# Picking three gathered columns of 25 on TensorE in two steps (run, then node in the run) instead of one column in one step

## The diff under test

The node index is taken apart as `run = index // 7` and `place = index % 7`, once, in the message stage, for the last three columns of every group. In the attention layers GpSimd gathers 22 columns. For each of the three others VectorE makes one one-hot over (partition, run), 14 runs of 7 nodes; for each run TensorE does three matmuls, one for each bf16 piece, of 504 columns (7 nodes x 72), all into one bank, so that PSUM holds the whole run with its pieces added; VectorE multiplies it by a mask over the 7 places and reduces it to one row. The one-hots have three buffers, one a column, and are made one group ahead, at the start of a group; the piece tables and the PSUM areas are laid out again to fit. The core of the diff (left out: declarations, the layout of memory, and the iota of the run numbers):

```diff
-FEW = G - 1
-SLICE = 14
-SLICES = NJ // SLICE
-HOTS = 3
+RUN = 7
+RUNS = NJ // RUN
+PICKS = 3
+FEW = G - PICKS
...
-CUT = 58
-PIECE_PARTS = slices((28, 28, 2, 28, 12))
+CUT = 56
+PIECE_PARTS = slices((28, 28, 28, 14))
...
+            act.dma_start(pick_src, m.src.rearrange("(p g t) -> p g t", p=P, t=G)[:, :, FEW:G]).then_inc(picks_in, 16)
...
-                nc.vector.tensor_scalar(m.node_of[:, :], m.node_ids[:, :], -float(E), None, ALU.add)
+                dve.wait_ge(picks_in, 16)
+                run, place = m.pick_run[:, :, :], pick_place
+                nc.vector.tensor_copy(m.run_of[:, :], m.run_ids[:, :])
+                nc.vector.tensor_copy(place, pick_src)
+                dve.drain()
+                nc.vector.tensor_scalar(run, place, 1.0 / RUN, 0.5 / RUN - 0.5, ALU.mult, ALU.add)
+                dve.drain()
+                nc.vector.tensor_scalar(run, run, ROUND, None, ALU.add)
+                dve.drain()
+                nc.vector.tensor_scalar(run, run, -ROUND, None, ALU.add)
+                dve.drain()
+                nc.vector.scalar_tensor_tensor(place, run, -float(RUN), place, ALU.mult, ALU.add)
+                dve.drain()
+                nc.vector.tensor_tensor(m.pick_mask[:, :, :].rearrange("p g (c r) -> p (g c) r", r=RUN),
+                                        along(place.rearrange("p g c -> p (g c)"), 2, RUN),
+                                        along(lanes[:, 0:RUN], 1, GROUPS * PICKS), ALU.is_equal)
...
                 sp.wait_ge(gathered[q % 2], 16 * FEW * (2 * i + q // 2 + 1))
-                sp.wait_ge(spread, 4 * i + q + 1)
...
-                nc.tensor.matmul(ps_lane, lane, m.ident[:, :], start=True, stop=True).then_inc(spread, 1)
-
-            def pick(k, g):
-                for b in range(SLICES):
-                    pe.wait_ge(hot_ready, SLICES * g + b + 1)
-                    for j in range(SLICE):
-                        node = b * SLICE + j
-                        done = nc.tensor.matmul(ps_rows[k].rearrange("p s c -> p (s c)"), hots[b % HOTS][:, j, :],
-                                                m.pieces(slice(node, node + 1)).rearrange("p j s c -> p (j s c)"),
-                                                start=node == 0, stop=node == NJ - 1)
-                    done.then_inc(hot_used, 1)
-
+                for c in range(PICKS):
+                    done = nc.tensor.matmul(ps_lane[:, c, :], lane[:, c, :], m.ident[:, :], start=True, stop=True)
+                done.then_inc(spread, 1)
+
+            def pick(g):
+                for c in range(PICKS):
+                    pe.wait_ge(hot_ready, PICKS * g + c + 1)
+                    for b in range(RUNS):
+                        pieces = m.pieces(slice(b * RUN, (b + 1) * RUN))
+                        for piece in range(PIECES):
+                            done = nc.tensor.matmul(ps_rows[c], hots[c][:, b, :], pieces[:, :, piece, :],
+                                                    start=b == 0 and piece == 0, stop=b == RUNS - 1 and piece == PIECES - 1)
+                    done.then_inc(picked, 1)
+
+            spread_lane(0)
             with pe.Fori(0, PAIRS) as i:
                 for k in range(2):
-                    spread_lane(2 * i + k)
-                    pick(k, 2 * i + k)
-            spread_lane(2 * PAIRS)
-            pick(0, 2 * PAIRS)
+                    spread_lane(2 * i + k + 1)
+                    pick(2 * i + k)
+            pick(2 * PAIRS)
...
             def make_hot(g):
                 dve.wait_ge(spread, g + 1)
-                for b in range(SLICES):
-                    dve.wait_ge(hot_used, SLICES * g + (b + 1 if b else HOTS))
-                    nc.vector.tensor_tensor(hots[b % HOTS], along(ps_lane, 1, SLICE),
-                                            along(m.node_of[:, b * SLICE:(b + 1) * SLICE], 2, P),
+                for c in range(PICKS):
+                    nc.vector.tensor_tensor(hots[c], along(ps_lane[:, c, :], 1, RUNS), along(m.run_of[:, :], 2, P),
                                             ALU.is_equal).then_inc(hot_ready, 1)
 
-            def body(q, g, i, ahead=True):
+            def take_picked(k, g):
+                for c in range(PICKS):
+                    dve.wait_ge(picked, PICKS * g + c + 1)
+                    mask = m.pick_mask[:, bass.ds(g, 1), c * RUN:(c + 1) * RUN].rearrange("p g r -> p (g r)")
+                    nc.vector.tensor_tensor(chosen, ps_rows[c], along(mask, 2, ROW), ALU.mult)
+                    dve.drain()
+                    nc.vector.tensor_reduce(rows_g[k][:, FEW + c, :], chosen.rearrange("p r c -> p c r"), AX.X, ALU.add)
+                    dve.drain()
+
+            def body(q, g, i, ahead=2):
                 k, n = q % 2, 2 * i + q // 2
-                if ahead:
-                    lane_of((q + 2) % AHEAD, g + 2, i + (q + 2) // AHEAD)
+                take_picked(k, g)
+                if ahead > 0:
+                    make_hot(g + 1)
+                if ahead > 1:
+                    lane_of(g + 2)
                 nc.vector.tensor_copy(adst_s[:, :, 0:1], adst[1 - k][:, :, G:W])
                 nc.vector.tensor_copy(score[:, :, 0:1], maxima[1 - k][:, :, G:W])
+                nc.vector.tensor_copy(terms[:, :, 0:1], sums[1 - k][:, :, G:W])
...
-                dve.wait_ge(hot_used, SLICES * (g + 1) + HOTS)
-                picked = rows_g[k][:, FEW, :]
-                nc.vector.tensor_copy(picked, ps_rows[k][:, 0, :])
-                for piece in range(1, PIECES):
-                    dve.drain()
-                    nc.vector.tensor_tensor(picked, picked, ps_rows[k][:, piece, :], ALU.add)
-                dve.drain()
                 dve.wait_ge(gathered[k], 16 * FEW * (n + 1))
...
-                if ahead:
-                    make_hot(g + 2)
-
-            for g in range(2):
-                lane_of(g, g, 0)
-                make_hot(g)
+
+            lane_of(0)
+            make_hot(0)
+            lane_of(1)
```

More of the change, by code:

```diff
@@ L16 @@
 TAIL = N - (NP - 1) * NJ
+RUN = 7
+RUNS = NJ // RUN
+ROUND = 12582912.0
 PAIRS = GROUPS // 2
@@ L45 @@
 U32 = mybir.dt.uint32
+U8 = mybir.dt.uint8
 ALU = mybir.AluOpType
@@ L165, in __init__ @@
         self.one_hot = sb("one_hot", [P, 2, G, HI + LO], BF16)
+        self.run_ids = sb("run_ids", [NP, RUNS], I32)
         self.node_ids = sb("node_ids", [NP, NJ], I32)
@@ L173, in __init__ @@
         self.h_nodes = sb("h_nodes", [NP, NJ, D])
-        self.node_of = sb("node_of", [NP, NJ])
+        self.run_of = sb("run_of", [NP, RUNS])
+        self.pick_run = sb("pick_run", [P, GROUPS, PICKS])
+        self.pick_mask = sb("pick_mask", [P, GROUPS, PICKS * RUN], U8)
         self.h_aside = dram("h_aside", (NP, NJ * D))
@@ L192, in pieces, with run_hots @@
         return v[:, J.start * n:J.stop * n].rearrange("p (j s c) -> p j s c", s=PIECES, c=ROW)
-    def hot_slices(self):
+    def run_hots(self):
+        n = RUNS * P
         spare = self.one_hot[:, :, :, :].rearrange("p s g c -> p (s g c)")
         at = (NJ - CUT) * PIECES * ROW
-        n = SLICE * P
-        return [v.rearrange("p (j e) -> p j e", e=P) for v in (self.dst_hi[:, 0:n], self.dst_lo[:, 0:n], spare[:, at:at + n])]
+        return [v.rearrange("p (b e) -> p b e", e=P) for v in (self.dst_hi[:, 0:n], self.dst_lo[:, 0:n], spare[:, at:at + n])][0:PICKS]
     def area(self, at, *shape, parts=P, dt=F32, of=None):
@@ L646, in message_edges @@
     adst_cleared = sem("adst_cleared")
+    picks_in = sem("picks_in")
     lanes_ready = sem("lanes_ready")
@@ L666, in message_edges @@
     zeros = m.area(at, 500)
+    pick_src = m.area(at + 500, GROUPS, PICKS, dt=I32)
+    pick_place = m.area(at + 500 + GROUPS * PICKS, GROUPS, PICKS)
     at += G * D
@@ L747, in _ @@
             nc.gpsimd.iota(m.chunk_tmp[:, 5, :].bitcast(I32), pattern=[[1, LO]], base=0, channel_multiplier=0)
+            nc.gpsimd.iota(m.run_ids[:, :], pattern=[[1, RUNS]], base=0, channel_multiplier=RUNS)
             nc.gpsimd.iota(m.node_ids[:, :], pattern=[[1, NJ]], base=E, channel_multiplier=NJ).then_inc(lanes_ready, 1)
@@ L1282, in attention_edges @@
     hot_ready = sem("hot_ready")
-    hot_used = sem("hot_used")
+    picked = sem("picked")
     W = G + 1
@@ L1310, in attention_edges @@
     args = take(2, H, W)
+    chosen = take(RUN, ROW)
     terms = m.psum[:, 0:ACC * W].rearrange("p (c g) -> p c g", c=ACC)
[L1312 to L1316, removed]
+    weights = m.psum[:, 1792:1792 + H * W].rearrange("p (h g) -> p h g", h=H)
+    lane = m.chunk_tmp[:, 0:PICKS, :]
+    hots = m.run_hots()
+    ps_lane = m.psum[:, 2048:2048 + PICKS * P].rearrange("p (c e) -> p c e", c=PICKS)
+    ps_rows = [m.psum[:, 2560 + c * 512:2560 + c * 512 + RUN * ROW].rearrange("p (r c) -> p r c", r=RUN) for c in range(PICKS)]
     src_v = m.src.bitcast(U32).rearrange("(p f) -> p f", p=P)
@@ L1442, in _, with lane_of @@
             dve.sem_inc(carries_ready, 1)
-            dve.sem_inc(hot_used, HOTS)
             def flat(v):
```

(8 more changed lines are left out.)

## What the kernel has to compute

```python
h = (x @ W.T).reshape(n, H, C)
a_src = jnp.einsum('nhc,hc->nh', h, a_s)
a_dst = jnp.einsum('nhc,hc->nh', h, a_d)
alpha = jax.nn.leaky_relu(a_src[src] + a_dst[dst] + a_edge, 0.2)
amax = jax.ops.segment_max(alpha, dst, num_segments=n)
ex = jnp.exp(alpha - amax[dst])
den = jax.ops.segment_sum(ex, dst, num_segments=n)
alpha = ex / den[dst]
out = jax.ops.segment_sum(alpha[:, :, None] * h[src], dst, num_segments=n)
```

## The kernel as it stood

| | |
|---|---|
| median of 3 runs | 12391.87 us (12389.83 to 12396.08) |
| the profiled execution, its time | 12394.89 us |
| its span | 12393.1 us |
| granted TensorE clock, mean | 0.661 |
| PE busy | 5279.5 us (43%) |
| DVE busy | 7671.0 us (62%) |
| ACT busy | 2616.5 us (21%) |
| POOL busy | 9169.8 us (74%) |

### Its profile

How to read it: one execution, slowest core, us unless ns; L and a number is a source line. 1 busy time by engine, 2 the same in 40 slices (tenths; PEclk the granted TensorE clock), 3 DMA queues, 4 the chain that set the end, 5 groups by cost and what they waited for, 6 DMA issues and landing times. The chain is left out here.

```text
span 12393.1 us, 110101 instructions
## 1 busy us (share of the span) xinstructions
PE 5279.5 (43%) x36423; PEld 4340.9 (35%) x36423; DVE 7671.0 (62%) x7199; ACT 2616.5 (21%) x2525; POOL 9169.8 (74%) x9632
## 2 busy tenths in 40 slices
PE   4555555444444534434434434333334434434431
PEld 3444444333332433333333333323333333333331
DVE  5555553111111388888888888737788888888884
ACT  1222222222221122222222222211222222222221
POOL 6777777777776677777777777767777777777775
PEclk7666665555555577777776776756777777766765
DMA  4333333333332122222222222212222222222222
GB/s 134 80 79 78 79 80 80 80 80 80 80 80 66 36 62 65 62 62 65 62 62 65 62 62 63 63 40 52 62 62 65 62 62 65 62 62 65 62 62 64
DMA packets 509908, 839.28 MB, mean 68 GB/s; under 512 B 294809, under 2 KB 299516, under 8 KB 500874
## 3 DMA queue, kind: packets, MB, share of 16 engines
q0 software_dynamic: 307968, 335.26, 15.1%
q10 hardware_dynamic: 59980, 339.78, 6.9%
q1 hardware_dynamic: 141918, 163.77, 5.8%
HBM read 481.08 MB, written 361.81 MB: 68 GB/s over the span
## 5 line engine op out<-in xcount | busy, mean ns | idle before, releaser
L1367 POOL DMA_INDIRECT work<-att_table,idx x6000 | 5681.1, 947 | 1871.9 <-issue 1827.9
L757 POOL DMA_INDIRECT work<-relu_table,idx x3125 | 2956.6, 946 | 961.0 <-issue 952.1
L1383 PE MATMUL psum<-h_nodes,dst_hi 128*128 128x216 bf16 x7000 | 1038.4, 320 | 4136.2 <-DVE dst_hi L1456 4134.7
L1383 PEld LDWEIGHTS psum<-h_nodes,dst_hi 128*128 128x128 bf16 x7000 | 802.7, 121 | 4289.5 <-DVE dst_hi L1456 4202.2
L931 DVE TENSOR_TENSOR_SCAN work<-work,psum 128x1664 f32<-128x1664 f32 x125 | 452.6, 3621 | 2635.6 <-ACT psum L832 2635.6
L1456 DVE TENSOR_TENSOR dst_hi<-psum,node_of 128x1792 bf16<-128x1792 f32 x750 | 1513.8, 2018 | 70.9 <-issue 65.8
L799 PE MATMUL psum<-work,ident 128*128 128x512 f32 x1000 | 744.4, 900 | 1764.1 <-DMA work<-relu_table,idx 1764.1
L793 PEld LDWEIGHTS psum<-w_edge,stream 65*128 65x128 f32 x6250 | 1002.6, 254 | 332.1 <-ACT psum L832 330.5
L793 PE MATMUL psum<-w_edge,stream 65*128 65x64 f32 x6250 | 1041.7, 343 | 172.2 <-ACT psum L832 172.2
L1496 DVE TENSOR_TENSOR psum<-work,psum 128x1700 f32<-128x1700 f32 x250 | 799.2, 3197 | 430.5 <-ACT work L1409 430.5
L799 PEld LDWEIGHTS psum<-work,ident 128*128 128x128 f32 x1000 | 295.6, 325 | 2039.5 <-DMA work<-relu_table,idx 1784.0
(11 more groups left out here) (252 smaller groups left out, 7593.5 us busy)
## 6 DMA issues: line engine op xcount, KB each, us to landing
edge_rows<-work ACTq DMA_DIRECT2D x250, 900.0 KB, 3.7
stream<-in_edge_attr SPq DMA_DIRECT2D x125, 800.0 KB
edge_sums<-work ACTq DMA_DIRECT2D x125, 800.0 KB, 3.4
work<-att_table,idx POOLq DMA_INDIRECT x6000
work<-relu_table,idx POOLq DMA_INDIRECT x3125
work<-adst_edges SPq DMA_DIRECT2D x250, 50.0 KB, 1.8
work<-att_table SPq DMA_DIRECT2D x2, 3528.0 KB, 15.5
adst_edges<-work ACTq DMA_DIRECT2D x1, 6250.0 KB
```

The costliest lines, as they stand in the source:

```text
L757: pool.indirect_dma_start(rows_g[k][:, t, :], None, m.relu_table, bass.IndirectOffsetOnAxis(m.idx[:, q, t:t + 1], 0)).then_inc(gathered[k] ...
L1367: pool.indirect_dma_start(rows_g[k][:, t, :], None, m.att_table, bass.IndirectOffsetOnAxis(m.idx[:, q, t:t + 1], 0)).then_inc(gathered[k], 16)
L1383: done = nc.tensor.matmul(ps_rows[k].rearrange("p s c -> p (s c)"), hots[b % HOTS][:, j, :], m.pieces(slice(node, node + 1)).rearrange("p ...
```

## A guess before measuring

It took another engine than GpSimd to bound: TensorE's picks plus a serial hand-over, 27.3 + 1.5 + 6.0 + 0.5 + 1.5 + 2.0 + 0.4 = 39.2 us a group against 30.2, some 2200 us more: 14500 us, 14150 to 14950.

## Measured

Run time went up by 15.5%.

| | before | after |
|---|---|---|
| median | 12391.71 us (4 runs) | 14317.7 us (4 runs, 14315.64 to 14320.57) |
| span of the profiled execution | 12393.1 us | 14318.8 us |
| granted TensorE clock, mean | 0.661 | 0.795 |
| PE / DVE / POOL busy, us | 5279.5 / 7671.0 / 9169.8 | 9588.6 / 6959.0 / 8687.4 |

The ratio is 1.155, 95% interval 1.153 to 1.157: slower by 1926 us, inside the predicted range. TensorE has 4309 us more of busy time, while VectorE and GpSimd have less than before.

What follows compares the result with a forecast made beforehand.

Steps and rivals of the forecast that it cites:

- The floor of the gathers: GpSimd in the attention layers: 22 gathers instead of 24 lower the floor from 30.2 to 27.7 us a group, 630 us in all.
- TensorE's picks, 27.3 us at 2.4 GHz: TensorE, attention layers: 126 matmuls of 504 columns a group at about 0.217 us take 27.3 us and no longer hide.
- The three one-hot buffers serve one group: Attention layers: VectorE can rewrite the three buffers only after the group's last pick, so the picks no longer hide.
- The hand-over, 1.5 + 6.0 + 0.5 + 0.4 = 8.4 us: After the last pick: third column's mask and reduce 1.5 us, three one-hots 6.0, index copy 0.5, hand-overs 0.4.
- TensorE's program order: Spread for group g+2 stands ahead of picks g+1, its indices copied only behind the one-hots: 0.5 us.
- The spreads, 1.5 us at the full clock: TensorE, each group: three spreads, 0.40 us each at full clock, take about 1.5 us.
- 2 us a group for the clock that falls in the gap: TensorE's idle 8 us lets the clock fall, so about 4 us of picks run at half speed, 2 us more.
- The sum, 39.2 us a group and 2200 us in all: Attention layers: all terms give 39.2 us a group, 9 us over 30.2, some 2200 us for 250 groups.
- The preparation in the message stage: Message stage: the change's preparation there costs some 10 us.
- VectorE's other work and the gathers fit under the picks: Attention layers: VectorE's remaining work and GpSimd's gathers hide under TensorE's picks; no time added.
- The other side: Rival: wide matmuls faster than by columns, picks overlapping one-hots, 22 gathers bound the group, 11765 us; faster 0.03.

## Review

### Why the prediction was right

The main cause of the outcome: with three columns picked, a group is bound no more by GpSimd's gathers but by a closed loop in which TensorE's picks (27.6 us, with 1.44 us of spreads ahead of them) and VectorE's work for the next picks (8.5 us) run one after the other. A turn takes 37.6 us where the gathers took 30.2 us before, over 250 groups. With the order of that work alone changed, so that each one-hot is made while TensorE still picks another column and the spreads come behind the first column's picks, the same work took 11759.2 us instead of 14317.7 us.

- **The floor of the gathers falls to 27.7 us a group, 630 us in all.** Right, but hidden. With the overlapping order the kernel took 11759.2 us, with only one of the three bf16 pieces picked 11776.5 us: 27.7 us a group in both, 6 us under and 12 us over the 11765 us that 22 gathers give.
- **TensorE's picks, 27.3 us at 2.4 GHz.** At the full clock they take 26.8 us. In the trace after, 42 matmuls of 504 columns start in 8.92 us at a granted clock of 1.00, 0.2124 us each, where 0.217 was scaled up from 216 columns; 0.5 us a group too much. The Trainium skill ("TensorE: Matmul & The Clock Gate", Back-to-back issue gap) gives columns / 2.4 GHz + 2.5 ns for the spacing of isolated matmuls, 212.5 ns here, and the trace agrees. The same section says that a real stream of weight loads and matmuls sustains about 131 ns at 512 columns; this kernel is such a stream, and it did not.
- **The three one-hot buffers serve one group, so they are rewritten only behind the last pick.** They were, but the reason is wrong: it was VectorE's program order, all masks and reduces first and then all one-hots. With the same three buffers, and each one-hot made right behind its own column's mask and reduce, TensorE no longer waited.
- **The hand-over, 1.5 + 6.0 + 0.5 + 0.4 = 8.4 us.** It measured 8.48 us. Inside it the errors cancel: mask and reduce took 1.95 us instead of 1.5 (the reduce of 504 elements 1.04 us, not 0.6), the one-hots 5.8 instead of 6.0, and the waits some 0.2 instead of 0.4.
- **TensorE's program order puts the spread for group g+2 ahead of picks g+1.** Right. Moving the spreads alone behind the first column's picks took 887 us off, 13430.7 us.
- **The spreads, 1.5 us at the full clock, and 2 us a group for the clock that falls in the gap.** The spreads' figure came out, 1.44 us, but by luck: they ran at the half clock. At the full clock the three cost 0.66 us, as the overlapping order shows. So 0.8 us of the 1.44 are the clock's, and it took another 0.7 us of the first 24 picks in one group (5.96 us instead of 5.26; 0.9 us on the mean, and 2.3 us where the clock rose latest). That the clock falls is right, and its cost of some 1.5 us a group, 1.7 on the mean, is near the 2 us; but the forecast put all of it on picks. With the spreads moved that became so, 2.3 us, though TensorE had idled only 4.15 us. With no idle time at all the clock stayed at 1.00.
- **The sum, 39.2 us a group and 2200 us in all.** Measured 37.6 us and 1926 us. The 1.6 us too much are the spreads at their true full-clock price (0.8), the clock (0.5) and the spacing of the matmuls (0.5, of which 0.2 come back as the end of the last one), less 0.1 for the hand-over. In the other direction, 59 of the 1926 us lie behind the last gathers of the two layers, which the sum did not count.
- **The preparation in the message stage, some 10 us.** It shows nowhere: the attention layers' first gather starts at 4303.6 us, before the change at 4304.6.
- **VectorE's other work and the gathers fit under the picks.** Right: VectorE waited 1213.5 us of 3500 for TensorE, and picking one piece instead of three, with all of VectorE's work kept, ran at the gathers' pace.
- **The other side: picks overlapping with one-hots, 11765 us.** Not what this order does, but within 6 us of what the same work took when it was ordered so. Of its two conditions only the overlap was needed, not matmuls faster than by columns: with the overlap TensorE's group took 27.44 us, just level with the gathers.

### What to carry to other kernels

When work moves from a bound engine to an idle one, add up the closed loop that the new work joins, hand-over included, not the engine's free time: TensorE here was 78% busy in the attention layers (3108 of the 4000 us from 5000 on) and still set the pace. If one buffer set serves every turn, refill each buffer as soon as its own consumer is done, and keep an engine's next turn's preparation from standing in its program ahead of this turn's ready work; here that order alone was worth 18% of the time. And the gain per unit moved ends sharply: two columns gained 2.6%, the third in the same order lost 15.5% against the kernel before, and the third in the overlapping order gained 5.2%.

### What the hardware showed

- A shorter gap did not make the picks behind it faster. Behind 8.5 us without a matmul the granted clock was at half for 6.8 us, from 4.5 us after the last matmul (8024.4) to 2.8 us after work resumed (8032.8). With the spreads moved the gap was 4.15 us, and the clock was at half for 6.8 us again, from 2.1 us after the last matmul to 4.8 us after work resumed. The shorter gap hid less of the slow stretch, and what stood behind it was picks only: 24 of them took 7.6 us, against 5.96 us behind the longer gap. Windows of 2 us of the kernel after, around the longer gap:

```profile
8026.00:8028.00 2.00, 0.00 (x0) 0.00 (x0) 1.85 (x2) 0.00 (x0) 1.70 (x2) 1.00 0.22 37
8028.00:8030.00 2.00, 0.00 (x0) 0.00 (x0) 2.00 (x2) 0.00 (x0) 1.39 (x3) 0.72 0.14 21
...
8034.00:8036.00 2.00, 2.00 (x8) 0.92 (x7) 1.63 (x7) 0.00 (x0) 0.00 (x0) 0.58 0.00 0
```

- Equal gaps do not cost the same every time. In two groups one behind the other, each behind some 8.5 us without a matmul, the first 24 picks took 5.96 us (from 8034.3) and 7.59 us (from 8072.0) in the kernel after; in the second the clock was back at 1.00 only 6 us after work had resumed (8070.5). Windows of the second:

```profile
8070.00:8072.00 2.00, 1.50 (x7) 1.43 (x8) 1.70 (x8) 0.00 (x0) 0.00 (x0) 0.50 0.05 9
...
8076.00:8078.00 2.00, 2.00 (x9) 0.88 (x8) 2.00 (x1) 0.37 (x2) 0.00 (x0) 0.84 0.00 0
```

- On VectorE a reduce of 504 fp32 elements to 72 sums over a strided axis took 1.06 us on the mean, while the masked product of the same 504 elements, one operand in PSUM, took 0.68 us.
